# A two-layer model: norms of the second cross attention, the router's block and the end of the soft experts rearranged

**Profiler page.** The page is one execution under the profiler, slowest core; times in us unless marked ns, Lnnn a source line. Parts: engine busy times, 40 slices in busy tenths (PEclk is TensorE's granted clock), DMA queues, the critical chain, the costliest instruction groups (busy, mean ns, idle before and its releaser), DMA issues. The chain is left out here.

```text
span 1633.3 us, 25315 instructions
## 1 busy us (share of the span) xinstructions
PE 1433.3 (88%) x9884; PEld 995.2 (61%) x9884; DVE 1027.8 (63%) x1811; ACT 648.2 (40%) x1268; POOL 463.4 (28%) x779
## 2 busy tenths in 40 slices
PE   6896999999999999999999996689996585767876
PEld 4553777777777777777777774545554483455532
DVE  5895567766677667766776554432335634959995
ACT  2452645455445554454545541211111322626430
POOL 0362652816627348075281101100001220000000
PEclk9997999999999999999999998789998666888989
DMA  3434222032212231223203000530000000000000
GB/s 113 143 120 151 74 93 75 20 113 67 76 47 71 93 88 45 75 74 93 71 24 111 1 8 0 207 138 0 1 1 8 14 1 1 1 1 0 0 1 26
DMA packets 107366, 91.72 MB, mean 56 GB/s; under 512 B 85872, under 2 KB 92528, under 8 KB 104176
## 3 DMA queue, kind: packets, MB, share of 16 engines
q1 hardware_dynamic: 107248, 90.11, 17.8%
HBM read 69.62 MB, written 20.47 MB: 55 GB/s over the span
## 5 line engine op out<-in xcount | busy, mean ns | idle before, releaser
L1663 PE MATMUL ps<-xT,wf 128*128 128x512 f32 x640 | 310.8, 609 | 15.5 <-PEq L1221 8.3
L1114 DVE SCALAR_TENSOR_TENSOR hd_vT<-ps,wf,hd_vT 128x510 f32<-128x510 f32 (+2 forms) x192 | 142.9, 746 | 87.4 <-ACT hd_vT L1922 82.9
L1663 PEld LDWEIGHTS ps<-xT,wf 128*128 128x128 f32 x640 | 112.2, 193 | 113.3 <-issue 100.7
L2057 DVE SCALAR_TENSOR_TENSOR hd_bp<-ps,w,hd_E 128x512 f32<-128x512 f32 (+1 forms) x256 | 138.6, 608 | 24.4 <-issue 24.4
L1748 PE MATMUL ps<-hd_wo,hd_gT 128*128 128x256 f32 x512 | 127.0, 392 | 7.1 <-DVE x L2109 6.9
L1114 DVE SCALAR_TENSOR_TENSOR hd_kq<-ps,wf,hd_kq 128x510 f32<-128x510 f32 (+2 forms) x96 | 71.6, 746 | 95.6 <-ACT hd_kq L1916 93.4
L2109 DVE SCALAR_TENSOR_TENSOR x<-ps,hd_inv,x 128x256 f32<-128x256 f32 x256 | 105.8, 475 | 37.2 <-PE ps L1748 27.5
L1212 POOL TENSOR_TENSOR h_inv_inv<-h_inv_inv,h_inv_prod 128x31 f32<-128x31 f32 (+15 forms) x217 | 117.1, 540 | 17.0
L314 PE MATMUL ps<-xT,gate 128*128 128x512 f32 x256 | 115.4, 605 | 5.7 <-PEq L194 5.7
L1748 PEld LDWEIGHTS ps<-hd_wo,hd_gT 128*128 128x128 f32 x512 | 95.5, 194 | 27.7 <-DVE x L2109 8.7
L1209 POOL TENSOR_TENSOR h_inv_prod<-h_inv_low,h_inv_inv 128x31 f32<-128x31 f32 (+15 forms) x217 | 106.0, 489 | 17.5
(11 more groups left out here) (282 smaller groups left out, 2928.9 us busy)
## 6 DMA issues: line engine op xcount, KB each, us to landing
hd_cbc<-crow_d SPq DMA_DIRECT2D x16, 1024.0 KB, 5.4
wf<-in_wf SPq DMA_DIRECT2D x16, 646.0 KB, 4.5
kT_d<-ks_kc SPq DMA_DIRECT2D x16, 512.0 KB, 2.7
hd_kq<-kT_d SPq DMA_DIRECT2D x16, 512.0 KB, 6.0
hd_Z<-invT_d SPq DMA_DIRECT2D x64, 64.0 KB, 3.1
hd_wo<-in_wo SPq DMA_DIRECT2D x16, 256.0 KB, 2.7
gate<-in_gate SPq DMA_DIRECT2D x1, 4096.0 KB, 15.8
h_inv_gram<-gram_d SPq DMA_DIRECT2D x28, 128.0 KB, 3.3
```

The costliest lines, as they stand in the source:

```text
L1114: done(n, nc.vector.scalar_tensor_tensor(out=acc[:, :, back:T], in0=raw[:, :, 0:T - back], scalar=taps[:, TAPS - 1 - back:TAPS - back], in ...
L1663: last = nc.tensor.matmul(k.ps[:, g, :], wf[e][:, at:at + P], k.xT[:, c, g * BANK:(g + 1) * BANK], start=c == 0, stop=c == KT - 1)
L2057: last = nc.vector.scalar_tensor_tensor(out=out[:, b, v], in0=k.ps[:, bank + c, 0:2 * n].rearrange("p (n t) -> p n t", n=2), scalar=col(k. ...
```

**Timings so far.**

- time, median of 3 runs: 1629.58 us (1629.48 to 1631.48)
- profiled execution, its own time: 1635.06 us
- its span: 1633.3 us
- TensorE busy: 1433.3 us (88%), granted clock 0.928
- VectorE busy: 1027.8 us (63%)
- ScalarE busy: 648.2 us (40%)

**Computes.**

```python
x = x + L0_attn(layernorm(x), ...)
x = x + L0_xattn(layernorm(x), ctx, ctx)          # softmax(q^T k / 16) over 256 channels, per batch
x = x + L0_ffn(layernorm(x), ...)                 # router (top 2 of 8), gated experts
x = x + L1_attn(layernorm(x), ...)                # windowed attention
x = x + L1_xattn(layernorm(x), ctx, ctx)
x = x + L1_ffn(layernorm(x), ...)                 # top 2 of 8 for each output channel, soft experts

def L1_xattn(q, k, v):                            # 8 heads of 32 rows; columns are channels
    qn = qh / max(sqrt(sum(qh * qh, rows)), 1e-12)
    kn = kh / max(sqrt(sum(kh * kh, rows)), 1e-12)
    sm = softmax(5.0 * einsum('bhdq,bhdk->bhqk', qn, kn))
    return einsum('bhqk,bhdk->bhdq', sm, vh)

def L1_ffn(h, router_w, router_b, expert_w, expert_b):
    probs = softmax((h @ router_w.T + router_b).reshape(T, O, E))
    w, sel = top_k(probs, 2);  w = w / sum(w)
    c = zeros((T, E)).at[t, sel].add(w)           # summed over the 256 output channels
    return einsum('te,teo->to', c, einsum('th,eoh->teo', h, expert_w) + expert_b)
```

**Patch.** In the second cross attention the sums of squares are computed with the squares as the stationary operand, so that they come out compact, one number for each token block and head; the inverse root is computed from them on VectorE; the one of k goes into the exponential as its scale, and the one of q is spread out again by a product with the identity. The router's work is put into the experts' block, with its products between the first and second unit. The context of the first cross attention is loaded by batches. In the soft experts, the outputs of the last four tiles use six banks, VectorE's order is another at the end, and each tile is stored when it is complete.

```diff
# loads
-                load(sp, k.ctx[:], tokens(d["ctx"]), k.ctx_loaded)
+                for b in range(B):
+                    load(sp, k.ctx[:, 2 * b:2 * b + 2], tokens(d["ctx"])[:, 2 * b:2 * b + 2], k.ctx_loaded[b])
# first cross attention, TensorE
-            pe.wait_ge(k.ctx_loaded, 16)
             for b in range(B):
+                pe.wait_ge(k.ctx_loaded[b], 16)
# experts: moe_router_0 is gone, its instructions are in this block
             for u in range(UNITS + 1):          # TensorE
                 if u < UNITS:
                     gate_up(u)
+                if u == 0:
+                    route()
                 if u:
                     down(u - 1)
...
             for u in range(UNITS + 1):          # VectorE
                 if u < UNITS:
                     hidden(u)
+                if u == 0:
+                    choose()
+                if u == 1:
+                    mix()
+                    dve.wait_ge(mix_ready, 1)
                 if u:
                     add(u - 1)
# second cross attention, TensorE
-                    nc.tensor.matmul(k.ps[:, 6 + n % 2, :], k.diag[:], square[:, n % 2, :], start=True, stop=True).then_inc(summed, 1)
+            def sums(first, end):
+                for p in range(first, end):
+                    pe.wait_ge(ctx_squared, p + 1)
+                    pe.wait_ge(x_squared, p + 1)
+                    for n in range(2):
+                        for g in range(BLOCKS_OF):
+                            at = (2 * p + n) * PER + g * HEADS
+                            last = nc.tensor.matmul(k.ps[:, 6, at:at + HEADS], square[:, p, n, g * P:(g + 1) * P], k.diag[:, 0:P:D], start=True, stop=True)
+                last.then_inc(summed, 1)
+            def open_out(p):
+                pe.wait_ge(spread_ready, p + 1)
+                if p:
+                    pe.wait_ge(scaled, p)
+                for g in range(BLOCKS_OF):
+                    last = nc.tensor.matmul(k.ps[:, 7, g * P:(g + 1) * P], spread[:, p % 2, g, :], k.ident[:], start=True, stop=True)
+                last.then_inc(opened, 1)
...
+            sums(0, 1)
+            open_out(0)
+            for i in range(TILES):
                 scores(i)
+                if i == 0:
+                    sums(1, PAIRS)
+                if i % 2 and i + 1 < TILES:
+                    open_out((i + 1) // 2)
                 if i:
                     weigh(i - 1)
# second cross attention, VectorE
+            squares(0)
+            nc.vector.memset(ones[:], 1.0).then_inc(ones_ready, 1)
+            for p in range(1, PAIRS):
+                squares(p)
+            inverse_norms(0, 0, 1)
+            spread_out(0)
+            scale(0)
+            inverse_norms(1, 1, PAIRS)
+            spread_out(1)
+            for p in range(1, PAIRS):
+                scale(p)
+                if p + 1 < PAIRS:
+                    spread_out(p + 1)
+                finish(2 * p - 2)
+                finish(2 * p - 1)
# second cross attention, ScalarE
-                    nc.scalar.activation(expd[:, i % 2, j].rearrange("p h q -> p (h q)"), k.ps[:, j, :], ACT.Exp, scale=ALPHA).then_inc(exp_ready, 1)
+                    for half in range(KT):
+                        at = ((i % 2) * KT + half) * HEADS + j
+                        last = nc.scalar.activation(expd[:, i % 2, j, half, :], k.ps[:, j, half * C:(half + 1) * C], ACT.Exp, scale=inv[:, i // 2, 0, at:at + 1])
+                    last.then_inc(exp_ready, 1)
# soft experts
+        TAIL = UNITS - LAG - 1
+        FROM, RING = TAIL * ALL, (6, 7, 0, 1, 2, 3)
+        bank_of = lambda u: 6 + u % 2 if u < FROM else RING[(u - FROM) % len(RING)]
...
+            for p in range(ALL):                # TensorE, at the end
+                expert_outputs(TAIL + 1, p)
+            for p in range(3):
+                expert_outputs(TAIL + 2, p)
+            sums(B - 1)
+            turn(B - 1)
+            for p in range(3, ALL):
+                expert_outputs(TAIL + 2, p)
+            for p in range(ALL):
+                expert_outputs(TAIL + 3, p)
...
+            for t in range(TILES):              # the store
+                sp.wait_ge(summed_up, (t + 1) * (E1 + 1))
+                sp.dma_start(out[:, t, :], k.x[:, t, :]).then_inc(stored, 16)
+            sp.wait_ge(stored, 16 * TILES)
...
-                sp.dma_start(tokens(out), k.x[:]).then_inc(stored, 16)
```

More of the change, by code:

```diff
@@ L201, in moe_router_0 @@
         above, tied = sb("above", [P, TILES, E0, E0]), sb("tied", [P, TILES, E0, E0])
[L202 to L274, removed]
@@ L277, in moe_experts_0 @@
[L277 to L281, removed]
+        router_ready, square_done, inv_ready, logits_done = sem("router_s"), sem("square_s"), sem("inv_s"), sem("logits_s")
+        step, logits_read, shifted, exp_ready = Steps(sem("vector_step")), sem("logits_read"), sem("shifted"), sem("exp")
+        pool_step, mix_ready = sem("pool_step"), sem("mix_s")
@@ L294, in _ @@
         def _(pool):
+            pool.wait_ge(square_done, TILES)
+            nc.gpsimd.tensor_scalar(mean2[:], mean2[:], 1.0 / C, 1e-6, ALU.mult, ALU.add).then_inc(pool_step, 1)
+            pool.wait_ge(pool_step, 1)
+            nc.gpsimd.tensor_tensor(inv[:], mean2[:], k.neghalf[:, 0:TILES], ALU.pow).then_inc(pool_step, 1)
+            pool.wait_ge(pool_step, 2)
+            nc.gpsimd.tensor_scalar(inv[:], inv[:], float(C) ** -0.5, None, ALU.mult).then_inc(inv_ready, 1)
             moments.factors(pool)
@@ L303, in _, with route @@
             pe.wait_ge(k.gate_loaded, 16)
-            pe.wait_ge(k.linear_loaded, 16)
+            def route():
+                pe.wait_ge(router_ready, KT)
+                for i in range(TILES):
+                    for c in range(KT):
+                        last = nc.tensor.matmul(k.ps[:, 4, i * E0:(i + 1) * E0], k.xT[:, c, i * P:(i + 1) * P],
+                                                router[:, c, :], start=c == 0, stop=c == KT - 1)
+                last.then_inc(logits_done, 1)
             def gate_up(u):
@@ L340, in _ @@
         def _(act):
+            for i in range(TILES):
+                if i:
+                    act.wait_ge(square_done, i)
+                nc.scalar.activation(square[:], k.xn[:, i, :], ACT.Square, accum_out=mean2[:, i:i + 1]).then_inc(square_done, 1)
             for u in range(UNITS):
+                if u == 1:
+                    act.wait_ge(shifted, 1)
+                    nc.scalar.activation(prob[:], prob[:], ACT.Exp).then_inc(exp_ready, 1)
                 for h in range(HT):
@@ L350, in _, with choose @@
         def _(dve):
+            def choose():
+                dve.wait_ge(logits_done, 1)
+                dve.wait_ge(inv_ready, 1)
+                per_token = lambda v: v[:].unsqueeze(2).broadcast_to([P, TILES, E0])
+                nc.vector.tensor_tensor(logits[:], k.ps[:, 4, 0:TILES * E0].rearrange("p (i e) -> p i e", i=TILES),
+                                        per_token(inv), ALU.mult).then_inc(logits_read, 1)
+                dve.wait_ge(logits_read, 1)
+                nc.vector.tensor_reduce(top[:], logits[:], AX.X, ALU.max).then_inc(step.sem, step.one())
+                mine = logits[:].unsqueeze(3).broadcast_to([P, TILES, E0, E0])
+                other = logits[:].unsqueeze(2).broadcast_to([P, TILES, E0, E0])
+                nc.vector.tensor_tensor(above[:], other, mine, ALU.is_gt).then_inc(step.sem, step.one())
+                nc.vector.tensor_tensor(tied[:], other, mine, ALU.is_equal).then_inc(step.sem, step.one())
+                dve.wait_ge(step.sem, step.n)
+                nc.vector.tensor_tensor(prob[:], logits[:], per_token(top), ALU.subtract).then_inc(shifted, 1)
+                nc.vector.tensor_tensor(tied[:], tied[:], k.lower[:].rearrange("p (e j) -> p e j", e=E0).unsqueeze(1)
+                                        .broadcast_to([P, TILES, E0, E0]), ALU.mult).then_inc(step.sem, step.one())
+                dve.wait_ge(step.sem, step.n)
+                nc.vector.tensor_tensor(above[:], above[:], tied[:], ALU.add).then_inc(step.sem, step.one())
+                dve.wait_ge(step.sem, step.n)
+                nc.vector.tensor_reduce(before[:], above[:], AX.X, ALU.add).then_inc(step.sem, step.one())
+                dve.wait_ge(step.sem, step.n)
@@ new lines, in mix @@
+            def mix():
+                per_token = lambda v: v[:].unsqueeze(2).broadcast_to([P, TILES, E0])
+                dve.wait_ge(exp_ready, 1)
+                nc.vector.scalar_tensor_tensor(out=k.mix[:], in0=before[:], scalar=1.5, in1=prob[:],
+                                               op0=ALU.is_lt, op1=ALU.mult).then_inc(step.sem, step.one())
+                dve.wait_ge(step.sem, step.n)
+                nc.vector.tensor_reduce(total[:], k.mix[:], AX.X, ALU.add).then_inc(step.sem, step.one())
+                dve.wait_ge(step.sem, step.n)
+                nc.vector.reciprocal(total[:], total[:]).then_inc(step.sem, step.one())
+                dve.wait_ge(step.sem, step.n)
```

(175 more changed lines are left out.)

22 lines of the change are left out of this document (10 added, 12 removed).

**Effect.** Change in run time: -1.8%.

The changed kernel takes 1605.55 us (median of 4 runs, 1604.82 to 1608.16), the kernel before beside it 1630.47 us (4 runs, 1629.48 to 1631.48): 24.9 us less. The measured ratio is 0.9824, with a 95% interval from 0.9802 to 0.9845, which is 25.3 to 32.3 us of 1630.47. The two medians alone give 0.9847, just outside that interval, and the eight times do not show why, so the gain in the total is known only as 25 to 32 us. The forecast was 1590 us with a range of 1580 to 1602: right in direction, but the median lies 3.55 us above the range; only by the ratio, which makes it 1601.8 us, would it fall just inside.

A forecast was written before the change was run, and what follows sets the result against it. The prediction took four stretches that no other work overlaps, so each saving comes off the end: second cross attention 16, router 6, first cross attention 2.5, tail 15, together 39.5 us, giving 1590 us, range 1580 to 1602.

The forecast's parts named there:

- The chances: Whole kernel: the prediction gave faster 0.96, same 0.02 and slower 0.02.
- Second cross attention: VectorE loses about 24 us net, ScalarE gains some 6 us and becomes the bound at 3.8 us a tile; 16 us saved.
- First cross attention: TensorE's 11.82 us idle before its first product ends with the context load; a quarter load releases it earlier, 2.5 us saved.
- Router: Experts start 11.9 us earlier, 6.17 us of router products stay in TensorE's order, choosing hides under the second unit; 6 us saved.
- End of the soft experts: VectorE works about 37 of 53 us; six banks and early products save 13 us, storing only one tile after the end 2 us.
- The rival by which the kernel would end slower: Router's products or new gaps drop TensorE to half clock in the experts; four such units cost 42 us, 1632 us; chance 0.02.

**Why the prediction was right in direction and too large.**

The kernel became 24.9 us faster by the medians (29.2 us by the two traces) where 39.5 us were forecast. The main cause of the gain is the end of the soft experts, 12.8 us plus 3.0 us for the store by tiles, and then the router inside the experts' block, 9.5 us. The main cause of the shortfall is the second cross attention, which gave 4.75 us of the 16 us forecast. The chances look too sure: with a margin of two per cent the two kernels count as the same, to which the forecast gave 0.02.

- **Second cross attention: forecast 16 us, measured 4.75 us. This is the step that failed.** The forecast counted VectorE's lost reciprocals and ScalarE's longer exponentials and made ScalarE's chain, at 3.8 us a tile, the next bound. VectorE's part was right: its busy time fell by 24.7 us, where 24 us were forecast. ScalarE's did not grow by 6 us but fell by 7.0 us, because the roots, half of the squares and the table loads went as well. What the forecast put at nothing is the work that the compact norms give to TensorE: 24 products with 4 columns, each with a 128x128 square to load as the stationary operand, standing in TensorE's order between the scores of the first and of the second tile. They take 10.40 us there, at a granted clock of 0.50 (1.2 GHz), ScalarE waits 9.33 us for the second tile's scores and VectorE 12.51 us for the sums. In a kernel that leaves these products out this part, from its layer norm to the next, took 57.92 us instead of 67.49 us, 14.3 us below the kernel before (72.24 us). With the old norms put back it took 72.54 us. So without the late sums the compact norms would have been worth nearly what was forecast, and the late sums took two thirds of it back. Even then ScalarE's tiles come some 4.2 us apart and not 3.8 us. Whether the same sums cost less at another place in TensorE's order was not tried.
- **The length of those products follows the clock.** With wide products added in TensorE's idle time ahead of them, the clock was at 1.00 when they began and fell to 0.50 while they ran back to back, and they took 7.83 us. The first pair's sums, 8 products of the same form, took 1.94 us wholly at 1.00 and, in the changed kernel, 3.55 us at 0.50. The Trainium skill, "TensorE: Matmul & The Clock Gate", Part 1, has the array throttled by default, with activity releasing it. Here TensorE worked without a gap for 14.43 us, from 1376.55 to 1390.98, and the granted clock was 0.50 all through; the measurement decides.
- **First cross attention: forecast 2.5 us saved, measured 0.32 us lost.** A smaller step that failed too: the forecast took TensorE's 11.82 us of idling to end with the whole context's landing. What ended it was the block: the layer norm's block was over only when its last load was issued, and TensorE's first product came 0.44 us after that in both kernels (1026.78 and 1027.22 before, 1027.71 and 1028.15 after). Splitting one load into four added issues ahead of that point (1.93 us for the four, 0.40 us for the one). With the other eight loads issued a block later, the product came 2.99 us after the layer norm began instead of 6.81 us, and the stretch fell from 28.50 to 24.99 us.
- **Router: forecast 6 us, measured 9.54 us for router and experts.** The mechanism was right: its block went away, its products stayed in TensorE's order, and choosing ran under the second unit. The term was mis-sized mainly because the products, behind a unit of wide ones, ran at full clock, 3.63 us instead of 6.17 us: the 11.9 us of earlier start less 3.63 us are 8.3 us. With the router back in its own block they took 6.22 us, and router and experts 9.47 us more. The windowed attention behind them, which the change leaves alone, took 1.29 us longer (132.77 us, not 131.48 us); of its output products, the last tile but one ran at a granted clock of 0.55 instead of 1.00 and took 3.54 us instead of 2.00 us.
- **End of the soft experts: forecast 13 us and 2 us, measured 12.8 us and 3.0 us.** Here the reading held: VectorE's work was 36 us of 53 us, and with most waits gone 40.19 us are left. With the old end put back the trace showed 52.55 us and 5.19 us. The store that is left after the last sum is 128 KB and lands in 1.7 us, where 1,024 KB took 4.4 us. What the six banks, VectorE's new order and the earlier products are worth one by one was not tried.
- **The soft experts before their end** took 0.97 us less, which the forecast did not have and no run explains.

By the trace these, with 0.22 us by which the parts began later, come to 29.2 us. The medians' 24.9 us is smaller because the profiled execution of before was 4.6 us above its median, and that of the changed kernel 0.6 us. The rival by which the kernel would end slower, half clock in the experts, did not come: the first unit ran at 0.50 for its first 3.5 us, as it did for longer in the kernel before, and the units after it take 7.03 to 7.11 us in both.

What stays open is the size of each part in the total. Put back alone, the old norms, the old end and the separate router gave ratios of 0.9851, 0.9888 and 0.9848 against 0.9824, each uncertain by 0.2 to 0.3%, which is some 4, 10 and 4 us where the traces have 5.1, 15.4 and 8.1 us. The sizes above rest on the traces, and there each old part came back within 0.5 us of what it took in the kernel before.

**What to carry to other kernels.**

When work is moved off the bounding engine, cost what it becomes on the engine that receives it and find its place in that engine's order: products with few columns are cheap in columns but each still loads its stationary operand (in the late sums the weight loads were busy 4.00 of 4.00 us), and put between two tiles' scores they hold up the engines that wait for those scores. Before a load is split to arrive earlier, see what really ends the wait; where a block's end waits for the queue to issue its loads, fewer issues in that block help and more issues hurt. At the end of a kernel, compare the busy time of the last engine with the span from its first to its last instruction: what lies between is what more buffers and an earlier issue can win.

**What the runs showed of the hardware that was not expected.**

- The clock fell while TensorE was at work. In the kernel with wide products added it went from 1.00 to 0.75 to 0.50 while the late sums ran back to back; in the changed kernel it was at 0.50 through all 48 of their records (two to a float32 product), 0.217 us each. The kernel before shows the same fall in the router's own block, from 0.77 before 1057 to 0.50 until its 32 records with 8 columns ended. Behind a unit of wide products the same 32 records stayed at 1.00 and ran at 0.113 us each (3.63 us).
- The experts' first unit differs between executions: 9.14 to 9.26 us in the changed kernel's profile and in three variants whose experts are the same, 7.10 and 7.11 us in two others. The granted clock was 0.50 at its start in the former and 1.00 in the latter. Router, experts and windowed attention take 313.1 to 313.3 us with the slower unit and 309.7 us with the faster one, so some 3.5 us of the total go with it.
- An issue of a load takes 0.4 to 1.7 us on the queue in these traces, and not by its size: in the changed kernel 0.47 us for 2,048 KB of weights and 0.97 us for 1 KB of scales.
